# Fetching one gathered tile of 64 row by row from SyncE in the two plain edge passes of a four-layer graph network

## The chip, the cores and the metric

One core of a Trainium2 chip runs the whole program; the other seven are idle. The metric is device microseconds of one execution. A core has five engines, each with its own instruction stream: TensorE (PE), VectorE (DVE), ScalarE (ACT), GpSimd (POOL) and SyncE (SP). They meet only through semaphores. SP, ACT and POOL can issue DMA transfers; sixteen DMA engines carry them out.

## The reference, cut to what matters

A graph of 12,500 nodes with 128 features and 200,000 edges, sorted by destination, goes through four layers. The change touches the middle one, a graph convolution done twice, whose heart is a sum over edges:

```python
def _gcn_conv(x, src, dst, dinv, W, b, n):
    h = x @ W
    coef = (dinv[src] * dinv[dst])[:, None]
    msg = h[src] * coef
    out = jax.ops.segment_sum(msg, dst, num_segments=n)
    return out + b
```

The kernel scales the rows by `dinv` in the node tables ahead of and behind the edge sum, so what an edge pass has to do is: for each edge take row `src` of a table in device memory, and add up the rows of edges with the same `dst`.

## The kernel before, in words

Edges are cut into tiles of 128 (TE). 49 passes (NPASS) of 32 tiles each cover them. A pass is four units, v = 0 to 3, of eight tiles (UT) each; two units make a half, s = 0 or 1. `edge_pass` (L1328) is called twice, as E2 (L2564, from table 0) and as E3 (L2567, from table 1). Names with E_ in a trace stand for both.

In a unit, DVE copies eight columns of node numbers into `E_idx` (L1361) and builds eight one-hot matrices, `E_onehot`, from the ranks of the edges inside their tile (L1362 to L1365). POOL issues eight indirect DMAs, one a tile, each of which fetches 128 rows of 512 bytes at the 128 addresses of a column of `E_idx` into `E_got` (L1350). PE multiplies each one-hot matrix by its tile of rows (L1385), which adds the rows of equal destination. ACT copies the sums from PSUM into `E_sums` (L1407). SP stores a half of sums, 1 MB, to `runs` with one DMA (L1415).

The order is fixed by each engine's own loop over the 49 passes and by counting semaphores. There are four buffers of `E_got`, `E_onehot` and `E_idx`, one for each unit of a pass. DVE may begin unit n when PE has multiplied all of unit n - 4 (`sums_ready` at 2n - 6), POOL gathers a unit when its `E_idx` is there, and PE multiplies a unit when its one-hot matrices and all eight of its gathers are there (`gathered`) and ACT has emptied the PSUM banks (`evacuated`). ACT waits until the store of two halves ago is done (`stored`). SP only waits for four copies of ACT and issues the store.

In an earlier stage, `source_pass`, SP already issues transfers at addresses from registers: L1483 loads eight numbers from SBUF into registers, turns each into an address with a register operation and checks it against a bound, and L1486 issues one transfer of 128 rows for each. A similar sequence with twenty numbers stands at L846, and with four numbers, on POOL, at L1704.

Of the kernel before, what the change touches and what calls it, by code (L numbers as in the profile page):

```python
# [4 lines left out]
F32, I32, BF16 = mybir.dt.float32, mybir.dt.int32, mybir.dt.bfloat16  # L5
# [5 lines left out]
N, F, E = 12500, 128, 200000  # L11
# [10 lines left out]
TE = 128  # L22
FULL, REM = E // TE, E % TE
HB = 16
NPASS = -(-(FULL + 1) // (2 * HB))
# [61 lines left out]
def build(nc, a, out, ctx):  # L87
# [12 lines left out]
    def sb(name, shape, dt=F32, at=ctx):  # L100
        return at.enter_context(nc.sbuf_tensor(name, shape, dt))
# [4 lines left out]
    def count(name):  # L106
        return Count(ctx.enter_context(nc.semaphore(name)))
# [39 lines left out]
    def bank(n, k=1):  # L147
        return ps[:, n * 512:(n + k) * 512]
# [3 lines left out]
    stored = [count(f"stored{s}") for s in range(2)]  # L152
    tab_stored = [count(f"tab_stored{s}") for s in range(2)]
    gathered = [count(f"gathered{s}") for s in range(4)]
    idx_ready = [count(f"idx_ready{s}") for s in range(4)]
    onehot_ready = [count(f"onehot_ready{s}") for s in range(2)]
    sums_ready = [count(f"sums_ready{s}") for s in range(2)]
    evacuated = [count(f"evacuated{s}") for s in range(2)]
    scattered = [count(f"scattered{k}") for k in range(SLOTS)]
    window_in = [count(f"window_in{s}") for s in range(2)]  # L160
    nodes_in = [count(f"nodes_in{k}") for k in range(NWIN)]
# [5 lines left out]
    pause = count("pause")  # L167
    setup_dma = count("setup_dma")
# [156 lines left out]
    start = sb("start", [128, NCH, TE], at=work)  # L325
# [990 lines left out]
    UT = 8  # L1316

    def wait(eng, semaphore, n):

        if not isinstance(n, int) or n > 0:  # L1320
            eng.wait_ge(semaphore.sem, semaphore.at(n))

    run_view = runs.rearrange("(r t) f -> r t f", t=NT)

    def halves(i, s):
        return bass.ds((2 * i + s) * HB, HB)

    def edge_pass(name, tab_in):  # L1328
        buf = ExitStack()
        got = sb(name + "_got", [TE, 4, UT, F], at=buf)  # L1330
        onehot = sb(name + "_onehot", [TE, 4, UT, TE], at=buf)
        sums = sb(name + "_sums", [TE, 2, HB, F], at=buf)
        idx4 = sb(name + "_idx", [TE, 4, UT], I32, at=buf)
        rank4 = sb(name + "_rank", [TE, 4, UT], at=buf)
        numbers = bank(7)[:, 0:TE]
        with nc.Block() as block:
            @block.vector
            def _(dve):
                nc.vector.tensor_copy(numbers, iota_run[:, :])

        with nc.Block() as block:
            @block.gpsimd
            def _(pool):
                with pool.Fori(0, NPASS) as i:
                    for v in range(4):

                        pool.wait_ge(idx_ready[v].sem, idx_ready[v].at(i + 1))
                        pool.sem_inc(pause.sem, 1)
                        for t in range(UT):
                            nc.gpsimd.indirect_dma_start(got[:, v, t, :], None, tab_in, bass.IndirectOffsetOnAxis(  # L1350
                                ap=idx4[:, v, t:t + 1], axis=0)).then_inc(gathered[v].sem, 16)

            @block.vector
            def _(dve):
                def unit(i, v):
                    n = 4 * i + v

                    wait(dve, sums_ready[0], 2 * n - 6)
                    dve.sem_inc(pause.sem, 1)
                    tiles = bass.ds(n * UT, UT)  # L1360
                    nc.vector.tensor_copy(idx4[:, v, :], src_T[:, tiles]).then_inc(idx_ready[v].sem, 1)  # L1361
                    nc.vector.tensor_copy(onehot[:, v, :, TE - 1], in_last[:, tiles])  # L1362
                    nc.vector.tensor_copy(rank4[:, v, :], rank_T[:, tiles]).then_inc(dve_chain.sem, 1)
                    dve.wait_ge(dve_chain.sem, dve_chain.at(n + 1))
                    nc.vector.tensor_tensor(onehot[:, v, :, 0:TE - 1],  # L1365
                                            numbers[:, 0:TE - 1].unsqueeze(1).to_broadcast([TE, UT, TE - 1]),
                                            rank4[:, v, :].unsqueeze(2).to_broadcast([TE, UT, TE - 1]), ALU.is_equal
                                            ).then_inc(onehot_ready[0].sem, 1)

                for v in range(4):  # L1370
                    unit(0, v)
                with dve.Fori(1, NPASS) as i:
                    for v in range(4):
                        unit(i, v)

            @block.tensor
            def _(pe):
                def unit(i, v):
                    n = 4 * i + v
                    pe.wait_ge(onehot_ready[0].sem, onehot_ready[0].at(n + 1))  # L1380
                    pe.wait_ge(gathered[v].sem, gathered[v].at(16 * UT * (i + 1)))

                    wait(pe, evacuated[0], 2 * n - 2)
                    for t in range(UT):
                        ins = nc.tensor.matmul(bank(2 * (v % 2) + t // 4)[:, (t % 4) * F:(t % 4 + 1) * F], onehot[:, v, t, :],  # L1385
                                               got[:, v, t, :], start=True, stop=True)
                        if t % 4 == 3:
                            ins.then_inc(sums_ready[0].sem, 1)

                for v in range(4):  # L1390
                    unit(0, v)
                with pe.Fori(1, NPASS) as i:
                    for v in range(4):
                        unit(i, v)

            @block.scalar
            def _(act):
                with act.Fori(0, NPASS) as i:
                    for v in range(4):
                        s = v // 2  # L1400
                        if v % 2 == 0:

                            act.wait_ge(stored[s].sem, stored[s].at(16 * i))
                        for q in range(2):
                            act.wait_ge(sums_ready[0].sem, sums_ready[0].at(2 * (4 * i + v) + q + 1))
                            first = (v % 2) * UT + 4 * q
                            nc.scalar.activation(sums[:, s, first:first + 4, :].rearrange("p t f -> p (t f)"),  # L1407
                                                 bank(2 * (v % 2) + q), ACT.Copy).then_inc(evacuated[0].sem, 1)

            @block.sync  # L1410
            def _(sp):
                with sp.Fori(0, NPASS) as i:
                    for s in range(2):
                        sp.wait_ge(evacuated[0].sem, evacuated[0].at(4 * (2 * i + s + 1)))
                        sp.dma_start(run_view[:, halves(i, s), :], sums[:, s, :, :]).then_inc(stored[s].sem, 16)  # L1415
                for s in range(2):
                    sp.wait_ge(stored[s].sem, stored[s].at(16 * NPASS))
        for v in range(4):
            idx_ready[v].close(NPASS)
            gathered[v].close(16 * UT * NPASS)  # L1420
        onehot_ready[0].close(4 * NPASS)
        sums_ready[0].close(8 * NPASS)
        evacuated[0].close(8 * NPASS)
        for s in range(2):
            stored[s].close(16 * NPASS)
        dve_chain.close(4 * NPASS)
        buf.close()
# [1134 lines left out]
    border_pass("B1")  # L2562
    node_layer("L1", x_state[0], x_state[1], None, table[0])
    edge_pass("E2", table[0])  # L2564
    border_pass("B2")
    node_table("L2a", None, table[0], table[1])
    edge_pass("E3", table[1])  # L2567
    border_pass("B3")
    node_layer("L2b", x_state[1], x_state[0], table[1], table3)
# [25 lines left out]
```

## Time and profile before

| | |
|---|---|
| median of 3 runs | 12285.85 us (12284.65 to 12287.38) |
| the profiled execution | 12286.41 us |
| its span, first to last instruction | 12284.7 us |
| mean granted TensorE clock | 0.722 |
| POOL busy over the span | 8401.7 us (68%) |
| PE / DVE / ACT busy over the span | 6449.0 / 4907.7 / 3019.1 us |
| pass E2 (5498 to 7470 us): POOL / PE / DVE / ACT busy | 1479.06 / 730.62 / 327.67 / 234.02 us of 1972 |
| the same stretch: granted clock, DMA share | 0.58, 0.33 |

Busy time counts instructions that work on data; issuing a DMA from SP or ACT, register operations and waits are not in it. An indirect DMA of POOL is counted, since POOL itself works out the addresses. "Idle before" is the time an engine stood still ahead of an instruction, and the name behind the arrow is what ended that: an instruction or transfer of another engine, or "issue", where nothing but the engine's own sequence stood in the way. The names of SP's, ACT's and POOL's sequencers are SPq, ACTq and POOLq.

### The profile page before, as it was taken

To read this page: it belongs to the slowest core of one execution; us is meant where nothing else is said; L and a number is where in the kernel's file an instruction comes from. 1 tells how busy PE (TensorE), PEld (TensorE's weight loads), DVE (VectorE), ACT (ScalarE), POOL (GpSimd) and SP (SyncE) were. 2 spreads that over 40 slices of the span, in tenths; PEclk is the share of its full clock that TensorE was granted. 3 is DMA by queue.
4 is the path that set the end of the run, shared out by engine and by line. 5 is a ranking of instruction groups with operands and counts; after the bars stand their busy time and mean duration, and the time that the engine had idled before them with its cause. 6 is when DMAs were issued, how large, how long until landed. Compare 5 with 4: busy or idle time off the path is not lost. (4 is left out here: it accounts for less than half of the span.)

```text
span 12284.7 us, 146053 instructions
## 1 busy us (share of the span) xinstructions
PE 6449.0 (52%) x33894; PEld 4921.5 (40%) x33894; DVE 4907.7 (40%) x13977; ACT 3019.1 (25%) x5509; POOL 8401.7 (68%) x9102
## 2 busy tenths in 40 slices
PE   1366666678699999953333333333333423333333
PEld 1244444478455555543333333333333313333332
DVE  6355555554465655641111112111111424343344
ACT  4122222211554544531111110111111202222123
POOL 3677777744177777757777776777777647777773
PEclk6688888899899999975555556555555556666665
DMA  5733333367344444443333334333333533433433
GB/s 188 170 104 104 104 104 104 104 217 232 98 132 136 131 132 135 131 122 106 104 107 104 104 107 112 104 106 105 104 107 104 138 63 115 119 115 115 119 115 82
DMA packets 1153415, 1474.85 MB, mean 120 GB/s; under 512 B 408364, under 2 KB 893906, under 8 KB 1103137
## 3 DMA queue, kind: packets, MB, share of 16 engines
q1 hardware_dynamic: 871696, 894.29, 23.2%
q0 software_dynamic: 274944, 575.97, 17.3%
q10 hardware_dynamic: 6672, 3.41, 0.1%
q8 instruction: 42, 0.69, 0.0%
q14 instruction: 61, 0.49, 0.0%
HBM read 818.37 MB, written 654.59 MB: 120 GB/s over the span
## 5 line engine op out<-in xcount | busy, mean ns | idle before, releaser
L1350 POOL DMA_INDIRECT E_got<-table,E_idx x3136 | 2958.3, 943 | 1023.4 <-issue 955.1
L1385 PE MATMUL ps<-E_got,E_onehot 128*128 128x128 f32 x6272 | 1463.2, 427 | 2479.4 <-DMA E_got<-table,E_idx 2454.6
L1385 PEld LDWEIGHTS ps<-E_got,E_onehot 128*128 128x128 f32 x6272 | 1358.1, 329 | 2584.5 <-issue 2584.5
L1901 POOL DMA_INDIRECT m_got<-table,idx x1568 | 1483.2, 946 | 711.4 <-issue 475.7
L1617 POOL DMA_INDIRECT by_source<-to_send,pos_i x1568 | 1528.2, 975 | 489.3 <-issue 457.2
L2240 POOL DMA_INDIRECT a_got<-table,a_idx x1568 | 1482.3, 945 | 534.1 <-issue 477.6
L1361 DVE COPY E_idx<-src_T 128x8 int32 (+1 forms) x392 | 92.9, 237 | 3182.3 <-PE ps L1385 3181.5
L1407 ACT ACTIVATE E_sums<-ps 128x512 f32<-128x512 f32 x784 | 468.0, 597 | 3482.6 <-PE ps L1385 3482.6
L2327 PE MATMUL ps<-a_msg,a_onehot 128*128 128x136 f32 x3136 | 646.3, 385 | 353.5 <-DVE a_msg L2292 299.9
L2327 PEld LDWEIGHTS ps<-a_msg,a_onehot 128*128 128x128 f32 x3136 | 593.9, 281 | 401.9 <-issue 323.7
L1553 PE MATMUL ps<-of_bucket,up_to 128*128 128x400 bf16 x392 | 163.2, 416 | 777.7 <-DVE of_bucket L1505 692.7
L2013 DVE TENSOR_TENSOR m_got<-m_got,ps 128x512 f32<-128x512 f32 x392 | 269.7, 688 | 726.4 <-DMA m_got<-table,idx 571.1
L1556 PE MATMUL ps<-carry,pick_last 128*128 128x400 f32 x784 | 535.2, 777 | 0.0
L1728 PE MATMUL ps<-g_rows,g_onehot 128*128 128x130 f32 x3968 | 471.6, 278 | 92.8 <-ACT g_part L1691 62.5
L1728 PEld LDWEIGHTS ps<-g_rows,g_onehot 128*128 128x128 f32 x3968 | 453.2, 192 | 111.2 <-issue 111.0
L1913 PE MATMUL ps<-m_got,m_onehot 128*128 128x128 f32 x3136 | 455.8, 289 | 79.0 <-ACT m_got L1971 69.0
L1365 DVE TENSOR_TENSOR E_onehot<-ps,E_rank 128x1016 f32<-128x1016 f32 x392 | 476.9, 1217 | 14.3
L2346 ACT ACTIVATE a_sums<-ps 128x272 f32<-128x272 f32 x784 | 311.3, 397 | 688.4 <-PE ps L2327 673.4
L1521 DVE TENSOR_TENSOR s_picked<-ps,of_bucket 128x400 f32<-128x400 f32 x392 | 225.3, 575 | 635.0 <-ACT carry L1588 417.3
L1913 PEld LDWEIGHTS ps<-m_got,m_onehot 128*128 128x128 f32 x3136 | 381.7, 192 | 180.4 <-issue 178.2
L1572 PE MATMUL ps<-rows_in,turned_hot 128*128 128x128 f32 x3136 | 396.5, 280 | 107.4 <-ACT turned_hot L1592 105.6
L1553 PEld LDWEIGHTS ps<-of_bucket,up_to 128*128 128x128 bf16 x392 | 38.9, 99 | 1032.5 <-issue 1032.5
(431 smaller groups left out, 12577.7 us busy)
## 6 DMA issues: line engine op xcount, KB each, us to landing
runs<-E_sums SPq DMA_DIRECT2D x196, 1024.0 KB
g_rows<-by_source SPq DMA_DIRECT2D x124, 1056.0 KB
runs<-a_sums SPq DMA_DIRECT2D x98, 1088.0 KB
rows_in<-by_run SPq DMA_DIRECT2D x1568, 64.0 KB
runs<-m_sums SPq DMA_DIRECT2D x98, 1024.0 KB
E_got<-table,E_idx POOLq DMA_INDIRECT x3136
ea<-edge_attr SPq DMA_DIRECT2D x97, 512.0 KB
by_source<-valid SPq DMA_DIRECT2D x1, 27456.0 KB
```

The source lines that it names most:

```text
L1350: nc.gpsimd.indirect_dma_start(got[:, v, t, :], None, tab_in, bass.IndirectOffsetOnAxis(ap=idx4[:, v, t:t + 1], axis=0)).then_inc(gathered ...
L1365: nc.vector.tensor_tensor(onehot[:, v, :, 0:TE - 1], numbers[:, 0:TE - 1].unsqueeze(1).to_broadcast([TE, UT, TE - 1]), rank4[:, v, :].unsq ...
L1385: ins = nc.tensor.matmul(bank(2 * (v % 2) + t // 4)[:, (t % 4) * F:(t % 4 + 1) * F], onehot[:, v, t, :], got[:, v, t, :], start=True, stop ...
L1407: nc.scalar.activation(sums[:, s, first:first + 4, :].rearrange("p t f -> p (t f)"), bank(2 * (v % 2) + q), ACT.Copy).then_inc(evacuated[0 ...
L1556: nc.tensor.matmul(cum(q), pick_last[:, :], carry[:, :].unsqueeze(1).to_broadcast([TE, 4, BUCKETS]), start=False, stop=True).then_inc(cum_ ...
L1572: ins = nc.tensor.matmul(bank(4 + q)[:, t * F:(t + 1) * F], turned_hot[:, q, t, :], rows_in[:, v, 4 * q + t, :], start=True, stop=True)
L1617: nc.gpsimd.indirect_dma_start(by_source, bass.IndirectOffsetOnAxis(ap=pos_i[:, v, t:t + 1], axis=0), to_send[:, v, t, :], None).then_inc( ...
L1728: ins = nc.tensor.matmul(out_of(v % 2, g), onehot[:, v, g, k, :], rows_in[:, v, g, k * AW:k * AW + SUM_W], start=k == 0, stop=k == GTS - 1)
L1901: nc.gpsimd.indirect_dma_start(got[:, v, t, :], None, tab_in, bass.IndirectOffsetOnAxis(ap=idx4[:, v, t:t + 1], axis=0)).then_inc(gathered ...
L1913: ins = nc.tensor.matmul(bank(5 + r % 2)[:, t * F:(t + 1) * F], onehot[:, r, t, :], got[:, r // 2, (r % 2) * GT + t, :], start=True, stop= ...
L2240: nc.gpsimd.indirect_dma_start(got[:, g, t, :], None, table3, bass.IndirectOffsetOnAxis(ap=idx3[:, g, t:t + 1], axis=0)).then_inc(gathered ...
L2327: ins = nc.tensor.matmul(bank(4 + q % 4)[:, (t % 2) * RW:(t % 2 + 1) * RW], onehot[:, s, t, :], msg[:, s, t, :], start=True, stop=True)
```

## The change

In every second pass from pass 2 on (2, 4, to 48), the first tile of unit 3 is no longer gathered by POOL. SP fetches its 128 rows one by one with plain DMAs into `E_by_row`, which has two slots, and PE reads that tile from there. For this, SP loads 24 lists of 128 node numbers into `E_row_src` in a block of its own ahead of the pass (L1350 of the changed kernel); then, for each tile, it loads 16 numbers at a time into registers (L1447) and issues 16 transfers of 512 bytes (L1452), eight times over. A slot is filled again when PE has multiplied the tile that was in it (L1460). PE waits for four more semaphores in such a unit (L1404). The stores of the sums go from SP to ACT, behind ACT's own four copies (L1439). POOL's and PE's loops are written out for pairs of passes, since the two passes of a pair now differ.

```diff
--- before.py
+++ after.py
@@ -1333,22 +1333,42 @@
         idx4 = sb(name + "_idx", [TE, 4, UT], I32, at=buf)
         rank4 = sb(name + "_rank", [TE, 4, UT], at=buf)
         numbers = bank(7)[:, 0:TE]
+        TRIPS, PART = NPASS // 2, TE // 8
+        by_row = sb(name + "_by_row", [TE, 2, F], at=buf)
+        row_src = sb(name + "_row_src", [1, TRIPS, TE], I32, at=buf)
+        row_in = nodes_in[4:12]
+
         with nc.Block() as block:
             @block.vector
             def _(dve):
                 nc.vector.tensor_copy(numbers, iota_run[:, :])
 
+            @block.sync
+            def _(sp):
+                for j in range(TRIPS):
+                    first = (4 * (2 * j + 2) + 3) * UT * TE
+                    sp.dma_start(row_src[0:1, j, :], a["src"][first:first + TE].rearrange("(o e) -> o e", o=1)
+                                 ).then_inc(setup_dma.sem, 16)
+                setup_dma.close(16 * TRIPS)
+                sp.wait_ge(setup_dma.sem, setup_dma.at(0))
+
         with nc.Block() as block:
             @block.gpsimd
             def _(pool):
-                with pool.Fori(0, NPASS) as i:
+                def unit(i, v, first=0):
+                    pool.wait_ge(idx_ready[v].sem, idx_ready[v].at(i + 1))
+                    pool.sem_inc(pause.sem, 1)
+                    for t in range(first, UT):
+                        nc.gpsimd.indirect_dma_start(got[:, v, t, :], None, tab_in, bass.IndirectOffsetOnAxis(
+                            ap=idx4[:, v, t:t + 1], axis=0)).then_inc(gathered[v].sem, 16)
+
+                for v in range(4):
+                    unit(0, v)
+                with pool.Fori(0, TRIPS) as j:
                     for v in range(4):
-
-                        pool.wait_ge(idx_ready[v].sem, idx_ready[v].at(i + 1))
-                        pool.sem_inc(pause.sem, 1)
-                        for t in range(UT):
-                            nc.gpsimd.indirect_dma_start(got[:, v, t, :], None, tab_in, bass.IndirectOffsetOnAxis(
-                                ap=idx4[:, v, t:t + 1], axis=0)).then_inc(gathered[v].sem, 16)
+                        unit(2 * j + 1, v)
+                    for v in range(4):
+                        unit(2 * j + 2, v, int(v == 3))
 
             @block.vector
             def _(dve):
@@ -1375,23 +1395,31 @@
 
             @block.tensor
             def _(pe):
-                def unit(i, v):
+                def unit(i, v, rows, tiles, slot=None):
                     n = 4 * i + v
                     pe.wait_ge(onehot_ready[0].sem, onehot_ready[0].at(n + 1))
-                    pe.wait_ge(gathered[v].sem, gathered[v].at(16 * UT * (i + 1)))
+                    pe.wait_ge(gathered[v].sem, gathered[v].at(16 * tiles))
+                    if rows is not None:
+                        for q in range(4):
+                            pe.wait_ge(row_in[4 * slot + q].sem, row_in[4 * slot + q].at(32 * PART * (rows + 1)))
 
                     wait(pe, evacuated[0], 2 * n - 2)
                     for t in range(UT):
+                        tile = by_row[:, slot, :] if rows is not None and t == 0 else got[:, v, t, :]
                         ins = nc.tensor.matmul(bank(2 * (v % 2) + t // 4)[:, (t % 4) * F:(t % 4 + 1) * F], onehot[:, v, t, :],
-                                               got[:, v, t, :], start=True, stop=True)
+                                               tile, start=True, stop=True)
                         if t % 4 == 3:
                             ins.then_inc(sums_ready[0].sem, 1)
 
                 for v in range(4):
-                    unit(0, v)
-                with pe.Fori(1, NPASS) as i:
-                    for v in range(4):
-                        unit(i, v)
+                    unit(0, v, None, UT)
+                with pe.Fori(0, TRIPS // 2) as j:
+                    for h in range(2):
+                        r = 2 * j + h
+                        for v in range(4):
+                            unit(2 * r + 1, v, None, 15 * r + 2 * UT if v == 3 else 16 * r + 2 * UT)
+                        for v in range(4):
+                            unit(2 * r + 2, v, j if v == 3 else None, 15 * r + 3 * UT - 1 if v == 3 else 16 * r + 3 * UT, h)
 
             @block.scalar
             def _(act):
@@ -1406,18 +1434,36 @@
                             first = (v % 2) * UT + 4 * q
                             nc.scalar.activation(sums[:, s, first:first + 4, :].rearrange("p t f -> p (t f)"),
                                                  bank(2 * (v % 2) + q), ACT.Copy).then_inc(evacuated[0].sem, 1)
+                        if v % 2:
+                            act.wait_ge(evacuated[0].sem, evacuated[0].at(4 * (2 * i + s + 1)))
+                            act.dma_start(run_view[:, halves(i, s), :], sums[:, s, :, :]).then_inc(stored[s].sem, 16)
+                for s in range(2):
+                    act.wait_ge(stored[s].sem, stored[s].at(16 * NPASS))
 
             @block.sync
             def _(sp):
-                with sp.Fori(0, NPASS) as i:
-                    for s in range(2):
-                        sp.wait_ge(evacuated[0].sem, evacuated[0].at(4 * (2 * i + s + 1)))
-                        sp.dma_start(run_view[:, halves(i, s), :], sums[:, s, :, :]).then_inc(stored[s].sem, 16)
-                for s in range(2):
-                    sp.wait_ge(stored[s].sem, stored[s].at(16 * NPASS))
+                def tile(j, slot):
+                    for q in range(8):
+                        _, nodes = nc.values_load_multi_w_load_instructions(
+                            row_src[0:1, j, q * PART:(q + 1) * PART].rearrange("o a e -> o (a e)"),
+                            engines=(mybir.EngineType.SP,), min_val=0, max_val=N - 1)
+                        for e, node in enumerate(nodes):
+                            p = q * PART + e
+                            sp.dma_start(by_row[p:p + 1, slot, :], tab_in[bass.ds(node, 1), :]).then_inc(row_in[4 * slot + q // 2].sem, 16)
+
+                for h in range(2):
+                    tile(slice(h, h + 1), h)
+                with sp.Fori(1, TRIPS // 2) as j:
+                    for h in range(2):
+                        r = 2 * j + h
+
+                        sp.wait_ge(sums_ready[0].sem, sums_ready[0].at(2 * (4 * (2 * r - 2) + 4)))
+                        tile(bass.ds(r, 1), h)
         for v in range(4):
             idx_ready[v].close(NPASS)
-            gathered[v].close(16 * UT * NPASS)
+            gathered[v].close(16 * (UT * NPASS - (TRIPS if v == 3 else 0)))
+        for q in range(8):
+            row_in[q].close(16 * PART * TRIPS)
         onehot_ready[0].close(4 * NPASS)
         sums_ready[0].close(8 * NPASS)
         evacuated[0].close(8 * NPASS)
```

How the instructions stand shows it best on SP. These are all of SP's instructions in pass E2 before; ISA is a register operation, and a row that repeats is shown once with its count. `runs` is the store's target:

```order
L1412 UNCONDITIONAL_BRANCH
L1412 ISA
L1415 ISA
L1415 DMA runs<-E_sums 128x2048
L1414 ISA
L1415 ISA
L1415 DMA runs<-E_sums 128x2048
L1412 REGISTER_ALU
L1412 COMPARE_AND_BRANCH
```

In the changed kernel the same place, the top of SP's loop in E2, reads as follows (`E_row_src` holds the lists of node numbers, `E_by_row` is the tile that is filled, `table` is device memory):

```order
L1456 UNCONDITIONAL_BRANCH
L1456 ISA
L1460 ISA
L1447 ISA
L1447 TENSOR_LOAD E_row_src
L1447 ISA x32
L1452 ISA
L1452 DMA E_by_row<-table 1x128
L1452 ISA
L1452 DMA E_by_row<-table 1x128
```

The last two rows stand 16 times, then comes the next TENSOR_LOAD; a tile has eight such blocks and the loop's body two tiles, where it had two stores. The stores are gone from SP.

POOL's loop over one pass before (`E_got` is the target of a gather, `E_idx` the addresses):

```order
L1344 ISA
L1350 DMA E_got<-table,E_idx 128x128 x16
L1347 REGISTER_ALU
L1350 DMA E_got<-table,E_idx 128x128 x16
L1344 REGISTER_ALU
L1344 COMPARE_AND_BRANCH
```

And POOL's loop over a pair of passes in the changed kernel:

```order
L1367 ISA
L1362 DMA E_got<-table,E_idx 128x128 x16
L1359 REGISTER_ALU
L1362 DMA E_got<-table,E_idx 128x128 x16
L1359 REGISTER_ALU
L1362 DMA E_got<-table,E_idx 128x128 x16
L1359 REGISTER_ALU
L1362 DMA E_got<-table,E_idx 128x128 x15
L1367 REGISTER_ALU
L1367 COMPARE_AND_BRANCH
```

A pair has 63 gathers where two passes had 64; nothing else of POOL's order is different.

## Rows read from the trace of the kernel before

**Rows 1.** The page's costliest groups: busy, mean ns | idle before, releaser.

```profile
L1350 POOL DMA_INDIRECT E_got<-table,E_idx x3136 | 2958.3, 943 | 1023.4 <-issue 955.1
L1385 PE MATMUL ps<-E_got,E_onehot 128*128 128x128 f32 x6272 | 1463.2, 427 | 2479.4 <-DMA E_got<-table,E_idx 2454.6
...
L1361 DVE COPY E_idx<-src_T 128x8 int32 (+1 forms) x392 | 92.9, 237 | 3182.3 <-PE ps L1385 3181.5
L1407 ACT ACTIVATE E_sums<-ps 128x512 f32<-128x512 f32 x784 | 468.0, 597 | 3482.6 <-PE ps L1385 3482.6
```

**Rows 2.** Gather line in E2: ns min/median/max, first and last start us.

```profile
L1350 POOL DMA_INDIRECT E_got<-table,E_idx x1568: 940/944/957, 5500.0 to 7455.7; - x196
...
  issue: 477.6, 1567
```

**Rows 3.** The same line in E3.

```profile
L1350 POOL DMA_INDIRECT E_got<-table,E_idx x1568: 940/944/957, 7644.5 to 9600.3; - x196
```

**Rows 4.** Waits of SP in E2: us in total, times, longest.

```profile
SPq L1415 <- ACT E_sums L1407: 1896.5, 98, 26.8
```

**Rows 5.** Timeline at E2's two ends: start us, us taken, instruction.

```profile
5498.34 0.29 DVE L1339 COPY ps<-iota_run 128x128 f32<-128x128 f32 x1 [3.54 <-PEq L1035]
...
7455.67 0.94 POOL L1350 DMA_INDIRECT E_got<-table,E_idx  x1 [0.30 <-issue]
7461.12 3.49 PEld L1385 LDWEIGHTS ps<-E_got,E_onehot 128*128 128x128 f32 x16 [9.25 <-issue]
...
7470.02 0.35 SPq L1757 DMA_DIRECT2D B_lasts<-runs  x1
```

**Rows 6.** One load of eight numbers, source pass (1198 to 1206 us).

```profile
L1483 SPq FUSED_REGOPS  x9: 57/147/159, 1198.9 to 1201.4; - x9
L1483 SPq SEQ_ASSERT  x8: 18/18/18, 1199.8 to 1201.6; - x8
L1483 SPq TENSOR_LOAD <-tile_place x1: 525/525/525, 1199.0 to 1199.0; - x1
```

**Rows 7.** Asserts and loads of twenty numbers, and loads of four on POOL.

```profile
L846 SPq SEQ_ASSERT  x20: 18/18/37, 324.2 to 329.0; - x20
...
L846 SPq TENSOR_LOAD <-last_rows_i x5: 1541/1731/1872, 322.3 to 450.3; - x5
...
L1704 POOLq TENSOR_LOAD <-sum_at x124: 315/320/537, 2521.9 to 3072.7; - x124
```

**Rows 8.** Timeline of SP, 1201 to 1207 us: eight transfers.

```profile
1201.79 3.94 SPq L1486 DMA_DIRECT2D rows_in<-by_run  x8
```

**Rows 9.** The eight transfers' line, source pass (1198 to 1206 us).

```profile
L1486 SPq FUSED_REGOPS  x8: 37/37/42, 1201.6 to 1205.3; - x8
L1486 SPq MOVE rows_in<-by_run x8: 29/29/29, 1201.7 to 1205.3; - x8
L1486 SPq DMA_DIRECT2D rows_in<-by_run x8: 332/332/336, 1201.8 to 1205.4; - x8
```

**Rows 10.** Transfers of one row (256 bytes at L285, 4 at L703).

```profile
L285 SPq DMA_DIRECT2D edge_i<-dst x1: 246/246/246, 22.6 to 22.6; - x1
L285 SPq DMA_DIRECT2D edge_i<-src x1: 252/252/252, 25.6 to 25.6; - x1
...
L703 SPq DMA_DIRECT2D primed<-zeros x4: 207/220/42922, 96.7 to 160.8; - x4
```

**Rows 11.** DMA issues: count, median us from issue to landing.

```profile
L_agg<-runs,node_row POOLq DMA_INDIRECT x196, 2.6
```

**Rows 12.** The store's line in E2.

```profile
L1415 SPq DMA_DIRECT2D runs<-E_sums x98: 332/332/367, 5526.0 to 7465.7; - x98
```

**Rows 13.** The page's group of POOL's indirect DMAs in the source pass.

```profile
L1617 POOL DMA_INDIRECT by_source<-to_send,pos_i x1568 | 1528.2, 975 | 489.3 <-issue 457.2
```

## The prediction

> **What bounds the kernel now.** I read the page's groups first, then the two edge passes (E2, E3) alone. Two of the page's costliest groups are the gather on POOL and the matmul that eats it [rows 1]. POOL's idle time before a gather ends almost wholly in "issue": it waits for nobody. PE, ACT and DVE each wait for one of the others, and the chain begins at the gather. Pass E2 by itself says so again: 1568 gathers of 944 ns, the first starting at 5500.0 and the last at 7455.7, so one each 1955.7 / 1567 = 1.248 us, with 477.6 us of issue in 1567 gaps [rows 2]. E3 runs to the same beat, 7644.5 to 9600.3 [rows 3]. SP sits in E2 waiting for ACT's sums, 1896.5 us in 98 waits [rows 4]. So the passes are bound by how fast POOL can issue, and SP is nearly free. E2 as a whole lasts from 5498.34 to 7470.02, that is 1971.7 us; its last gather is issued at 7456.6, lands by 7461.1 and the next stage starts 13.4 us after that issue [rows 5].
>
> **What the change removes.** Per edge pass 24 of 1568 gathers: 24 x 1.248 = 30.0 us of POOL, 59.9 us for both. A pair of passes costs POOL 63 x 1.248 = 78.6 us from then on. That is the whole gain on offer, and it is had only if SP delivers one tile of 128 rows in under 78.6 us.
>
> **What it adds on SP.** Each tile is eight blocks: one TENSOR_LOAD of 16 node numbers, a register operation and a bounds assert for each number, then 16 transfers of 512 bytes, each behind an address operation and a MOVE. None of this is in the edge passes of before, but the source pass does the same sequence with 8 numbers and transfers of 128 rows. Its prices, one by one:
>
> - Numbers. REGOPS 147 ns and assert 18 ns [rows 6]. With the gaps between them, twenty asserts of another stage begin from 324.2 to 329.0, so one number takes 4.8 / 19 = 0.253 us [rows 7]. 16 make 4.04 us.
> - The load. 0.525 us for 8 numbers [rows 6], 0.32 for 4 (on POOL) and 1.54 to 1.87 for 20 [rows 7]. On the line from 8 to 20 (1.54), 16 cost 1.20 us. The slope from 4 to 8 would give 0.93; the median for 20, taken whole, 1.73. I take 1.20, and 0.1 us for the address operation ahead of it (1198.9 to 1199.0).
> - The transfer. Eight stand in 3.94 us [rows 8], so the pitch is (3.94 - 0.33) / 7 = 0.515 us, of which the transfer's own time is 0.332 [rows 9] and 0.183 are REGOPS, MOVE and gaps. What a one-row transfer takes to issue is shown only by a few at the start: 0.246 and 0.252 for 256 bytes, 0.207 at the least for 4 bytes [rows 10]. I take 0.246, so 0.429 a row and 6.86 us for 16. The ends are 0.207 and 0.332 (as if it cost what 128 rows cost).
>
> A block is 0.10 + 1.20 + 4.04 + 6.86 = 12.20 us, a tile 97.6 us. For reading instructions I add 1 us a tile: SP's loop body grows from two stores to two tiles. No row shows a loop of that length; the nearest price is a DMA's landing, 2.6 us [rows 11], once a trip of two tiles, so 0 to 1.3 us a tile. **A tile then costs SP 98.6 us, against 78.6 for POOL: the bound moves from POOL to SP.**
>
> On that loop the Trainium skill (Runtime: NRT & Kernel Launch, "Instruction fetch mechanics") says that a taken branch whose target lies outside a window of two 16 KiB pages stalls until the page is read. By that rule the term is there on every trip; without it the sum would be 48 us lower. The same section puts a register load at about 200 ns a register, which would make the load of 16 take 3.2 us, a tile 114.6 us and the sum 13,887 us; the row of 0.525 us for eight [rows 6] is a third of that, and the measurement decides.
>
> **What is beside other work.** SP has two slots, so it runs ahead of PE and only its rate counts. The wait that SP gets (sums_ready, before a tile) asks for the tile two before to have been multiplied; with SP late this happened a tile earlier, and the wait is over when SP comes to it. Behind it on SP stand only the next rows. PE's new wait for the rows is the one that ends last, once a pair: POOL and DVE may be at most four units ahead of PE, so POOL gathers up to three units past the stop, idles, and after it does the remaining five in about 50 us plus landing, well inside 98.6. The store moved to ACT costs ACT one issue of 0.332 us [rows 12] per two units, where ACT idles over 4 us before each of its copies (3482.6 / 784) [rows 1]: nothing, and if that cover were gone, 98 x 0.4 = 39 us a pass. SP loses it, which it needs to. A store on ACT starts after ACT's own copies, as it did on SP. POOL's gathers may get dearer beside SP's transfers: 975 ns instead of 944 in the source pass [rows 13], so 63 x 1.279 = 80.6 us a pair, still under SP's tile.
>
> **The sum.** Ahead of the pass SP now fetches the 24 lists in a block of its own: 24 x 0.29 + 2.6 to land = 9.6 us, and 0.7 us to the main block as before. Then 24 tiles x 98.6 = 2366.4 us. After SP's last issue the rest is that of before, 13.4 us, with a landing of 2.6 in place of 4.5: 11.5. One pass 0.7 + 9.6 + 2366.4 + 11.5 = 2388.2 us against 1971.7: +416.5, and +833 for both. The profiled execution took 12286.4 us (0.6 us over the median of the runs, 12285.85), so I forecast 13,119 us, some 6.8% slower.
>
> The bounds: with 0.207, 0.93 and nothing for reading, a tile is 8 x (0.10 + 0.93 + 4.04 + 6.24) = 90.5 us, and the time 12,730. With 0.332, 1.73 and 1.3, it is 114.3 us, and 13,872. Even is at (1971.7 - 21.8) / 24 = 81.2 us a tile.
>
> **Rivals.**
>
> SP keeps up, and the gain comes (faster). It needs a tile in 78.6 us: after 5.34 us for load and numbers, 0.280 us a row, so 0.097 us for the transfer itself. Then the time is 12286.4 - 59.9 + 2 x 9.6 = 12,246 us. For it: transfers with fewer rows do issue faster (0.246 against 0.332). Against: the shortest in the trace, of 4 bytes, is 0.207, over twice that. The numbers alone, 128 x 0.253 = 32 us, hang on no size. 5%.
>
> SP keeps up, but POOL's gathers slow to 975 ns beside it: 24 x 80.6 a pass instead of 24 x 78.6, so the gain is lost and the time is 12,340, about even. 2%.
>
> Rows queue on one DMA engine (far slower). If each row had to land before the next could start, 128 x 2.6 us [rows 11] = 333 us a tile, a pass of 8,009 us, and 24,360 us in all. For it: nothing in the trace issues 128 transfers of one row. Against: the transfers of the source pass leave each 0.515 us with no stall (332 to 336 ns each) [rows 9], which is a fifth of a landing, so they do overlap. 4%. The rule behind it is in the Trainium skill (DMA: Bandwidth & Descriptors, "Why a DMA increments its semaphore by 16 and not by 1"): a copy is spread over as many engines as divide its slowest dimension longer than one, 16 at most, and where there is nothing to divide it runs on one alone, the lowest-numbered. No row here shows which engine a row takes.
>
> **How the numbers follow.** A difference under 0.2% (25 us) can't be told from no change. Forecast with its bounds 89%, the rivals 5, 2 and 4%. The high end needs three dear cases at once, so I cut the range at a tile of 106.5 us: 12,730 to 13,500. Faster 5%, same 2%, slower 93%.
>
> **What would show it.** In the profile after: a pass of about 2390 us; SP issuing without a break, the row transfer near 0.25 us, its load of 16 near 1.2 us, its numbers 0.253 us each; PE's longest wait once a pair for E_by_row, POOL's for E_idx, which it hardly had before; the copies and stores of ACT unmoved in length. If POOL still idles in "issue" alone, SP kept up and I am wrong. If SP's transfers last over a microsecond, the queue is full and the engine rival is right.

## The result, and the profile after

The changed kernel takes 13223.69 us (median of 6 runs, 13217.52 to 13229.91) against 12285.19 us for the kernel before (6 runs, 12281.19 to 12287.38). The ratio is 1.0765, with a 95% interval of 1.0751 to 1.0778: slower by 938.5 us. The profiled execution took 13217.52 us. The forecast was 13,119 us.

The page's costliest groups of the changed kernel, to be read against [rows 1] (busy, mean ns | idle before, releaser):

```profile
L1362 POOL DMA_INDIRECT E_got<-table,E_idx x3088 | 2915.5, 944 | 1918.0 <-DVE E_idx L1381 989.8
L1409 PE MATMUL ps<-E_got,E_onehot 128*128 128x128 f32 x6176 | 1206.3, 380 | 1439.9 <-DMA E_got<-table,E_idx 1415.1
L1435 ACT ACTIVATE E_sums<-ps 128x512 f32<-128x512 f32 x784 | 461.0, 597 | 4425.6 <-PE ps L1409 4402.3
L1409 PE MATMUL ps<-E_by_row,E_onehot 128*128 128x128 f32 x96 | 38.0, 499 | 2205.0 <-DMA E_by_row<-table 2195.4
```

A gather still costs 944 ns, but POOL's idle time has grown from 1023.4 to 1918.0 us, and just over half of it (989.8) now ends with DVE's addresses. The new group of 96 matmuls is busy for 38.0 us and waits 2195.4 us for the rows that SP fetches. Not all of that wait is loss, since PE's wait for POOL's gathers fell from 2454.6 to 1415.1 us.

The waits of pass E2 (us in total, times, longest) show who holds whom:

```profile
PE ps L1409 <- DMA E_by_row<-table: 1096.0, 23, 51.9
PE ps L1409 <- DMA E_got<-table,E_idx: 712.0, 108, 25.5
POOL E_got L1362 <- DVE E_idx L1381: 509.9, 21, 59.4
POOL E_got L1362 <- issue: 464.3, 1523, 0.4
```

PE waits for the rows 23 times, once a pair of passes, some 48 us each. POOL's issue gaps are what they were [rows 2]. Of its 21 stops for `E_idx` the longest, 59.4 us, is the one at the start of the pass, which was there before as well (51.6 us); the other 20, 450.5 us in all, are new. The timeline of such a stop (start us, us taken, instruction, idle before and its releaser):

```profile
7721.63 0.79 PE L1409 MATMUL ps<-E_by_row,E_onehot 128*128 128x128 f32 x2 [49.26 <-DMA E_by_row<-table]
7722.22 8.34 PE L1409 MATMUL ps<-E_got,E_onehot 128*128 128x128 f32 x62
...
7725.44 0.17 DVE L1381 COPY E_idx<-src_T 128x8 int32 x1 [51.19 <-PE ps L1409]
...
7725.99 0.34 ACTq L1439 DMA_DIRECT2D runs<-E_sums  x1
7726.42 0.95 POOL L1362 DMA_INDIRECT E_got<-table,E_idx  x1 [21.29 <-DVE E_idx L1381]
```

The rows land, PE goes through everything POOL had gathered meanwhile, a finished unit lets DVE write new addresses, and only then POOL goes on. DVE had waited 51.19 us for PE, POOL only 21.29, since it still had units to gather.

SP sat 1896.5 us in waits [rows 4]; now no wait stands in its loop, and it issues without a break. Its line of numbers in E2 (ns min/median/max, first and last start):

```profile
L1447 SPq FUSED_REGOPS  x3248: 51/147/169, 5504.3 to 7915.6; - x192
L1447 SPq SEQ_ASSERT  x3072: 18/18/33, 5504.6 to 7915.7; - x192
L1447 SPq TENSOR_LOAD <-E_row_src x192: 1132/1136/3133, 5503.1 to 7910.6; - x192
```

Its line of rows:

```profile
L1452 SPq FUSED_REGOPS  x3072: 37/37/48, 5508.4 to 7921.9; - x192
L1452 SPq MOVE E_by_row<-table x3072: 29/29/39, 5508.5 to 7922.0; - x192
L1452 SPq DMA_DIRECT2D E_by_row<-table x3072: 224/225/997, 5508.6 to 7922.1; - x192
```

The asserts of one block of 16 numbers (window 6069 to 6076 us):

```profile
L1447 SPq SEQ_ASSERT  x16: 18/18/18, 6071.9 to 6075.7; - x16
```

One block of 16 rows in the timeline (start us, us taken):

```profile
5999.91 6.37 SPq L1452 DMA_DIRECT2D E_by_row<-table  x16
```

And the line that steps the loop's counter:

```profile
L1460 SPq ALU_OP  x11: 37/37/53, 5804.2 to 7822.4; - x11
```

The loop's counter is stepped eleven times, so a trip of two tiles takes (7822.4 - 5804.2) / 10 = 201.8 us, a tile 100.9. The prices in it: a load of 16 is 1.136 us; a number (6075.7 - 6071.9) / 15 = 0.253; a row (6.37 - 0.225) / 15 = 0.410.

The two ends of E2 in the timeline, which answer to [rows 5]:

```profile
5494.75 7.05 SPq L1350 DMA_DIRECT2D E_row_src<-src  x24
5494.78 0.29 DVE L1344 COPY ps<-iota_run 128x128 f32<-128x128 f32 x1 [3.56 <-PEq L1035]
...
5504.26 0.94 POOL L1362 DMA_INDIRECT E_got<-table,E_idx  x1 [59.38 <-DVE E_idx L1381]
...
7923.49 0.79 PE L1409 MATMUL ps<-E_by_row,E_onehot 128*128 128x128 f32 x2 [49.49 <-DMA E_by_row<-table]
7928.07 0.34 ACTq L1439 DMA_DIRECT2D runs<-E_sums  x1
7932.40 0.35 SPq L1803 DMA_DIRECT2D B_lasts<-runs  x1
```

E2 lasts from 5494.78 to 7932.40, 2437.6 us, where it took 1971.7: 465.9 us more. E3 lasts from 8104.18 to 10546.48, 470.6 us more than before. The two profiled executions differ by 931.1 us (13217.52 against 12286.41), so the two passes account for all of it, and the rest of the program ran 5.4 us shorter.

Two things in the trace are not in the forecast. The first stands beside ACT's stores. Here is one store in the timeline:

```profile
6012.06 0.34 ACTq L1439 DMA_DIRECT2D runs<-E_sums  x1
```

SP's rows in the five microseconds behind it (6012.9 to 6017.9):

```profile
L1452 SPq DMA_DIRECT2D E_by_row<-table x9: 224/225/933, 6012.8 to 6017.4; - x9
```

And all stores of E2, on ACT, where [rows 12] has them on SP:

```profile
L1439 ACTq DMA_DIRECT2D runs<-E_sums x98: 338/338/402, 5530.2 to 7928.1; - x98
```

Nine rows from 6012.8 to 6017.4 are one each 0.575 us instead of 0.410, and the longest took 933 ns to issue. The store's own issue is 338 ns instead of 332. The second thing is at SP's branch:

```profile
L1456 SPq COMPARE_BRANCH  x1: 53/53/53, 6106.4 to 6106.4; - x1
L1456 SPq FUSED_REGOPS  x1: 78/78/78, 6108.9 to 6108.9; - x1
```

The profile page has a line on the queue that carries instructions (packets, MB, share). In the kernel before it read:

```profile
q14 instruction: 61, 0.49, 0.0%
```

In the changed kernel:

```profile
q14 instruction: 342, 2.80, 0.1%
```

2.4 us pass between the branch and the loop's first instruction, and 281 more packets of some 8 KB (2.80 MB / 342) are read, nearly 12 for each of 24 pairs of tiles. The records of one trip also show ten stops of about 0.34 us on SP, one each 128 instructions or so. Stops and branch together are 5.8 us a trip, 2.9 a tile. E2 has 120 of these small stops, and 1.0 to 3.4 us after each of them begins, an 8 KB packet starts on the queue that carries instructions. That ties the stops to the reading of code, though no run here takes the reading away.

### The profile page after: what moved, and what is told of

Same layout as the page of the kernel before. It is cut to its first block and busy times, and to the rows that moved or that the text cites. A ratio compares the mean times of both kernels' runs of the same rounds, so it can differ in the third digit from the quotient of the medians.

```text
span 13215.8 us, 177321 instructions
## 1 busy us (share of the span) xinstructions
PE 6210.6 (47%) x33894; PEld 4710.7 (36%) x33894; DVE 4895.0 (37%) x13977; ACT 3014.1 (23%) x5509; POOL 8361.9 (63%) x9054
## 5 line engine op out<-in xcount | busy, mean ns | idle before, releaser
L1362 POOL DMA_INDIRECT E_got<-table,E_idx x3088 | 2915.5, 944 | 1918.0 <-DVE E_idx L1381 989.8
L1409 PE MATMUL ps<-E_got,E_onehot 128*128 128x128 f32 x6176 | 1206.3, 380 | 1439.9 <-DMA E_got<-table,E_idx 1415.1
L1409 PEld LDWEIGHTS ps<-E_got,E_onehot 128*128 128x128 f32 x6176 | 1146.9, 288 | 1495.4 <-issue 1493.8
L1409 PE MATMUL ps<-E_by_row,E_onehot 128*128 128x128 f32 x96 | 38.0, 499 | 2205.0 <-DMA E_by_row<-table 2195.4
```

## Experiments

Each ratio is to the runs of the kernel before on the same chip. The theory: SP's rate alone sets the time, and it is made of instructions issued one after another. The rivals: PE's or POOL's new waits, the moved stores, or the way SP's code is read.

### Two of SP's five instructions a row left out

The register operation that compares each number with its bound, and its assert, go; everything else of the changed kernel stays.

```diff
-                            engines=(mybir.EngineType.SP,), min_val=0, max_val=N - 1)
+                            engines=(mybir.EngineType.SP,), min_val=0, max_val=N - 1,
+                            skip_runtime_bounds_check_because="src is drawn from 0 to N - 1")
```

> The changed kernel without the register operation and the assert behind each loaded number; the rows fetched are the same. If SP's issue rate sets the passes (my theory), a tile falls by 128 x 0.253 = 32 us, from 100.9 to about 68 us, under POOL's 78.6: the bound goes back to POOL and the time is 12285 - 60 + 19 = 12,245 us, 0.3% faster than before, with PE waiting for gathers and no longer for E_by_row. If the row transfers themselves are the limit (one DMA engine, landing, contention; the rival), nothing is gained by fewer register operations: 13,224 us or within 50 us of it, and the row transfers issue slower than 0.225 us.

Measured: 12239.41 us (12231.11 to 12248.03) against 12276.38, ratio 0.9966 (0.9952 to 0.9979). A loss of 938 us has become a gain of 37. SP's waits in pass E2 of this kernel:

```profile
SPq L1447 <- PE ps L1409: 178.1, 21, 9.9
```

POOL's:

```profile
POOL E_got L1362 <- issue: 470.7, 1543, 0.3
POOL E_got L1362 <- DVE E_idx L1381: 58.9, 1, 58.9
```

And its loop's counter:

```profile
L1461 SPq ALU_OP  x11: 37/37/53, 5703.4 to 7270.9; - x11
```

A tile now comes each (7270.9 - 5703.4) / 20 = 78.4 us, POOL's own beat for a pair of passes, and 178.1 / 21 = 8.5 us of it SP waits: its work is 69.9 us, 31.0 less than 100.9, for 128 numbers at 0.253 (32.4). SP's loop is shorter too, 806 instructions instead of 1318, but all reading of code was 2.9 us a tile, so it can't be the 31. POOL's one wait left is the one at the start of the pass. The bound went back to POOL as the sum would have it, and no stage but SP's was changed.

### The same work on SP, with nobody waiting for it

POOL gathers all 64 tiles and PE uses those; SP fetches its rows as in the changed kernel and only SP waits for them. The rows fetched are not used.

```diff
-                        unit(2 * j + 2, v, int(v == 3))
+                        unit(2 * j + 2, v)
...
-                            unit(2 * r + 2, v, j if v == 3 else None, 15 * r + 3 * UT - 1 if v == 3 else 16 * r + 3 * UT, h)
+                            unit(2 * r + 2, v, None, 16 * r + 3 * UT, h)
```

> SP fetches all rows as in the changed kernel, but POOL gathers all 64 tiles too and PE multiplies those; nobody reads E_by_row, only SP waits for its own transfers. If SP's length is the length of the pass: 24 x 101 + 20 us a pass, 13,190 to 13,230 us in all, with POOL done 480 us before the pass ends. If the loss comes from PE's waits for the rows and what they do to POOL's and DVE's run-ahead: 12,285 + 20 = 12,305 us. POOL's gathers beside SP's rows: 1.248 us each if they don't mind, 1.279 if they slow as in the source pass.

Measured: 13244.15 us (one run), 14 us above the range that I had given. It is as slow as the changed kernel, though POOL, PE, DVE and ACT do the work of before. POOL's gathers in pass E2:

```profile
L1362 POOL DMA_INDIRECT E_got<-table,E_idx x1568: 940/944/961, 5502.7 to 7458.9; - x196
```

SP's rows beside ACT's stores (5520 to 7420 us):

```profile
L1452 SPq DMA_DIRECT2D E_by_row<-table x2372: 224/225/975, 5519.8 to 7419.7; - x198
```

And after the last store (7480 to 7920 us):

```profile
L1452 SPq DMA_DIRECT2D E_by_row<-table x576: 224/225/269, 7480.8 to 7915.1; - x192
```

POOL is at its last gather at 7458.9, as long a stretch as in [rows 2]; SP goes on for another 480 us alone. So the stops of PE and POOL in the changed kernel cost nothing of their own: they are the time for which SP is late. The two stretches of rows also differ: all of SP's work counted in, a row takes (7419.7 - 5519.8) / 2371 = 0.801 us beside the stores and (7915.1 - 7480.8) / 575 = 0.755 after them. POOL's gathers ended with the stores, so this alone doesn't say which of the two holds the rows.

### The stores: moved alone, and left out

First the kernel before, with nothing changed but that ACT issues the stores.

```diff
-            @block.sync
...
+                        if v % 2:
+                            act.wait_ge(evacuated[0].sem, evacuated[0].at(4 * (2 * i + s + 1)))
+                            act.dma_start(run_view[:, halves(i, s), :], sums[:, s, :, :]).then_inc(stored[s].sem, 16)
```

> The kernel before with one part of the change alone: the stores of the sums go by ACT's queue; POOL gathers every tile and SP does nothing in the passes. My theory: no change, 12,285 us within 12, since ACT idles over 4 us before each copy. If the move to ACT costs its issue on the path: 196 x 0.4 = 78 us, 12,363 us.

Measured: 12278.68 us against 12276.38, ratio 1.0 (0.9991 to 1.0009). On ACT the store costs nothing that can be measured. Then the changed kernel without the stores in its two edge passes, and without ACT's waits for them; the sums are thus not stored:

```diff
...
-                        if v % 2:
-                            act.wait_ge(evacuated[0].sem, evacuated[0].at(4 * (2 * i + s + 1)))
-                            act.dma_start(run_view[:, halves(i, s), :], sums[:, s, :, :]).then_inc(stored[s].sem, 16)
...
```

> The changed kernel without the stores of the sums in the two edge passes (the sums are left in SBUF). In the changed kernel 157 of 3072 row transfers of E2 take 0.3 to 1.0 us to issue in place of 0.225, and in e4 none does once the stores are over. If ACT's 1 MB stores hold up SP's transfers (four a tile, some 1.1 us each by e4's two stretches): none above 0.3 us here, a tile near 96.5 us in place of 100.9, 13,010 us. If POOL's gathers hold them up instead: as many slow ones as in the changed kernel, and 13,224 us.

Measured: 13063.02 us against 12279.52, ratio 1.0639 (1.0623 to 1.0655): 783.5 us over its kernel before instead of 938.5. The stores cost 155 us, 3.2 a tile, though less than the 4.4 that I had expected. POOL's gathers go on as before in this kernel, so it is the stores that hold the rows. SP's rows in E2 are even now (the greatest is 275 ns where it was 997):

```profile
L1444 SPq DMA_DIRECT2D E_by_row<-table x3072: 224/225/275, 5504.0 to 7845.7; - x192
```

PE still waits for them:

```profile
PE ps L1409 <- DMA E_by_row<-table: 1014.4, 22, 49.6
```

So a store that ACT issues is not felt on ACT but on SP. Whether it holds SP's rows by the bytes it moves or by the work of putting it into a queue, these runs don't tell.

### How SP's code is read

Two kernels fetch only 64 of the 128 rows of each tile, so that SP is ahead of POOL and the loop is half as long; the other 64 rows are zero. The first keeps the compare and assert of each number (some 660 instructions in the loop), the second drops them (some 410).

```diff
...
-                    for q in range(8):
+                    for q in range(0, 8, 2):
...
```

> The changed kernel with 64 of the 128 rows of such a tile fetched (the others are zero), bounds asserts kept: SP's loop has about 660 instructions. By SP's rate a tile takes some 51 us and SP waits for PE: 12,245 us. If a loop is read again on every trip because it is longer than 512 instructions: instruction packets on the queue of SP's code clearly above the 61 of before, by about 5 a trip, 110 in all.

> As e6 (64 rows a tile, the others zero), without the register operation and assert for each number: SP's loop has about 410 instructions. 12,245 us. If the window is 512 instructions, the loop is read once a pass: 61 instruction packets on that queue plus at most 20. If it is shorter than that, or code is read again anyway: about 3 a trip more, 66 in all.

Measured: 12228.76 and 12231.17 us (one run each) against 12279.52, both POOL's beat. The question was the code queue. The profile page's line of the one with the asserts:

```profile
q14 instruction: 222, 1.81, 0.0%
```

Of the one without:

```profile
q14 instruction: 173, 1.42, 0.0%
```

And there the loop's branch:

```profile
L1458 SPq COMPARE_BRANCH  x1: 45/45/45, 6047.9 to 6047.9; - x1
L1458 SPq FUSED_REGOPS  x1: 78/78/78, 6050.3 to 6050.3; - x1
```

I had expected the shorter loop to be read once and then kept. It isn't: it has 112 packets over the kernel before, more even than the 66 that I had put on reading it again (the longer loop has 161 for 110), and 2.4 to 2.9 us pass behind each of its 20 taken branches. The Trainium skill (Runtime: NRT & Kernel Launch, "Instruction fetch mechanics") gives an engine 32 KiB, 512 instructions, in two pages of 256, and a stall for a branch that leaves the current two. The packets seen here carry 8 KB, half of such a page. A loop of 410 can lie across three pages, and no row shows where a page begins, so the runs fall in with the rule on branches; what fell was my reading of it, that whatever is shorter than 512 instructions is kept. SP's loop of the source pass, which runs through 178 instructions, goes on 0.25 us behind its branch. Between 178 and 410 nothing was tried.

Then the changed kernel with SP's loop written out, so that it has no branch:

```diff
-                with sp.Fori(1, TRIPS // 2) as j:
+                for j in range(1, TRIPS // 2):
...
-                        tile(bass.ds(r, 1), h)
+                        tile(slice(r, r + 1), h)
```

> The changed kernel with SP's loop written out: the same transfers without a branch. In its trace SP stands 2.4 to 2.6 us after each of 22 branches and about 0.34 us once every 128 instructions. If the branch is a cost of its own: 22 x 2.5 = 55 us less, 13,170 us, the small stops stay. If code is read at a limited rate however it is laid out: 13,224 us within 15.

Measured: 13189.91 us against 12279.52, ratio 1.0739 (1.0725 to 1.0754); the intervals of this and of the changed kernel just touch. It is 910.4 us over its kernel before, 28 less than 938.5. Only 20 of the 22 branches are taken (at the end of each pass SP falls through in 0.05 us), so at 2.4 to 2.5 us each their stops had promised 49. Those stops are gone from the trace, and the small ones stay, 122 in E2. SP's records of both passes together show where the rest went. Register operations and the gaps between instructions, of which the written-out code has fewer, take 41 us less. The rows take 29 us more (0.2538 us each in the mean instead of 0.2491, with 379 over 0.29 us instead of 323), and the loads of 16 take 29 us more as well (median 1.224 us instead of 1.136). That makes 31 us less in the profiled executions. Why rows and loads got dearer was not tested.

### A tile that SP has time for, and the lists in fewer transfers

The changed kernel with a tile by rows in every fourth pass instead of every second, and the engines' loops and counts to match:

```diff
-        TRIPS, PART = NPASS // 2, TE // 8
+        TRIPS, PART = NPASS // 4, TE // 8
...
```

> The changed kernel with half as many tiles by rows: one of 128 (every fourth pass), each fetched just as slowly, 101 us. If SP's rate decides, it now has 4 x 39.9 = 157 us a tile and keeps up: POOL saves 24 gathers in all (30 us), the lists cost 2 x 6 us, so 12,267 us. If each tile by rows costs its own delay (PE's four waits, a landing, pairs of passes), half of the slowdown stays: 12,285 + 469 = 12,754 us.

Measured: 12254.23 us against 12276.38, ratio 0.9981 (0.9972 to 0.999). SP has four passes, about 157 us, for a tile of 101 us, and waits for PE 10 times (509.7 us in E2). The asserts may stay when the tile is rare enough.

Last, the kernel without the bounds' compare, whose 24 lists are now fetched by two transfers instead of 24:

```diff
-                for j in range(TRIPS):
...
+                sp.dma_start(row_src[0:1, 0:TRIPS - 1, :], a["src"][0:pair * TRIPS].rearrange("(o j e) -> o j e", o=1, j=TRIPS)
+                             [:, 1:TRIPS, 3 * UT * TE:3 * UT * TE + TE]).then_inc(setup_dma.sem, 16)
...
```

> e1 (no register operation and assert for each number) with the 24 lists fetched by two DMAs instead of 24. The block ahead of each pass falls from 9.6 to about 3 us: 13 us under e1, 12,226 us where e1 measured 12,239, 0.4% under the kernel before. If that block is hidden by the barrier or by POOL's start, the same as e1.

Measured: 12224.29 us (12223.74 to 12227.23) against 12280.43, ratio 0.9955 (0.9941 to 0.9969). SP at the start of E2, with the 24 transfers (the first experiment's kernel):

```profile
5493.10 7.05 SPq L1350 DMA_DIRECT2D E_row_src<-src  x24
5502.84 9.03 SPq L1453 DMA_DIRECT2D E_by_row<-table  x19
```

With two:

```profile
5491.75 0.67 SPq L1349 DMA_DIRECT2D E_row_src<-src  x1
5492.47 0.44 SPq L1352 DMA_DIRECT2D E_row_src<-src  x1
5496.06 14.68 SPq L1455 DMA_DIRECT2D E_by_row<-table  x32
```

The first row leaves 4.3 us after the first list instead of 9.7, which is 11 us in both passes. Each against its own kernel before, this one gains 56 us and the one with 24 transfers 37; the intervals, some 17 us to either side, are too wide to ask where the other 8 come from. Of the 59.9 us that POOL gives up, 56 are now kept. This is the fastest kernel of the case.

## Why the prediction came out as it did

The mechanism held: SP, at about 100 us a tile, took the bound from POOL at 78.6, the kernel without the compares shows that SP's instructions did it, and the kernel whose rows nobody reads that the waits of the others did not. The forecast was 98.5 us too low against the profiled execution. Term by term, for a tile on SP:

| term | forecast, us | measured, us |
|---|---|---|
| eight loads of 16 numbers | 9.6 | 8 x 1.136 = 9.1 |
| eight address operations | 0.8 | taken as forecast |
| 128 numbers | 32.3 | 128 x 0.253 = 32.4 |
| 128 rows, undisturbed | 54.9 | 128 x 0.410 = 52.5 |
| rows held beside ACT's stores | none | 3.2 |
| reading instructions | 1.0 | 2.9 |
| sum | 98.6 | 100.9 |

- **Reading instructions** is a mis-sized term. I took 0 to 1.3 us a tile from a DMA's landing once a trip [rows 11]. The branch's stop, 2.4 us a trip, is near that landing. What I left out are the stops inside the trip, ten of 0.34 us: SP, which issues without a break here, also stops in straight code. Worth (2.9 - 1.0) x 48 = 91 us.
- **The store moved to ACT**, which I put at nothing, costs ACT nothing indeed; missed is what the store does to another engine's transfers. I asked what ACT has queued behind the store, not what SP issues beside it. This is the largest miss, 155 us.
- **The row** was too dear, 0.429 for 0.410: I took 0.246 for a transfer of 256 bytes [rows 10], and one of 512 bytes took 0.225. This gives back 2.4 us a tile, or 115 us in both passes, and so hid most of the last miss. The sum came near partly by luck, because two errors cancel.
- **The load**, on the line between 8 and 20 numbers [rows 6, 7], was 1.136 for 1.20. The Trainium skill's figure of about 200 ns a register (Runtime: NRT & Kernel Launch, "Instruction fetch mechanics") would have been 3.2 us; it is 71 ns a register here.
- **The ends.** From E2's first instruction to SP's first block are 8.3 us (5494.78 to 5503.1) against 10.3, and from the end of SP's last row to the next stage 9.9 (7922.1 to 7932.40, less 0.4) against 11.5: 3.6 us a pass less.

The waits came as described: PE for `E_by_row` once a pair, POOL for `E_idx` after it had run ahead, none on SP, and ACT's copies at 597 ns as before [rows 1].

The rivals. That SP keeps up needed 78.6 us a tile; it has 69.9 only without the compares. That the gathers would slow to 975 ns: they stay at 943 to 945 in each of these kernels. (The 12,340 of this rival was not even, either: it is 54 us over the kernel before, and the prediction put the least visible difference at 25.) That rows queue behind one another on one engine: rows leave 0.410 us apart, and a tile in 100.9 us is a third of the 333 that this rival asked for. In the trace's DMA records of E2 each row's data is one packet of 512 bytes that takes 25 ns at the median, so even a single engine would not have been the limit. Which engine a row took, no run here shows.

## What to carry to other kernels

Before work is moved to an idle engine, count its instructions, not its bytes: here each row of 512 bytes cost SP five small instructions, and the bounds' compare of the addresses, 32 of 101 us, decided between 7.65% slower and 0.34% faster. A queue that seems free in its own engine's rows is to be looked at from the others too: give a large store's neighbours a price. SP, once it issued without pause, also showed stops that go with the reading of its code: on such an engine look for even gaps, and for one at the loop's branch.

## What the runs showed of the hardware

- A transfer of one row of 512 bytes takes SP 0.225 us to issue, one of 128 rows 0.332 [rows 9]: a fixed part is most of it.
- For 1 to 4 us after ACT issues a store of 1 MB, single transfers of SP take up to 0.997 us to issue; in E2 without the stores none takes over 0.275.
- SP stops some 0.34 us each 128 instructions or so, each time with a packet of 8 KB on the code queue. Behind the taken branch of its loops of some 410 to 1318 instructions it stands 2.4 us or more, behind that of a loop of 178 only 0.25.
